# Layer 0's opening: transfers in another order, banks of its own, and twelve products of zeros

**Trace summary.** How to read it: one execution, slowest core, us unless ns; L and a number is a source line. 1 busy time by engine, 2 the same in 40 slices (tenths; PEclk the granted TensorE clock), 3 DMA queues, 4 the chain that set the end, 5 groups by cost and what they waited for, 6 DMA issues and landing times.

```text
span 243.3 us, 5412 instructions; the slowest of 8 cores (236.7 to 243.3 us)
## 1 busy us (share of the span) xinstructions
PE 214.4 (88%) x2125; PEld 180.8 (74%) x2125; DVE 130.1 (53%) x273; ACT 116.3 (48%) x256; POOL 104.8 (43%) x102
## 2 busy tenths in 40 slices
PE   0579999788999998989867999999988999989695
PEld 0426778455877788877757899989978898878694
DVE  2115658984564399355563446876434558745401
ACT  2300164314241408546825567677376776671730
POOL 5001605481111556635674375245766563235400
PEclk9999999999999999999996899999999999999999
DMA  6997741202266565644262222223724222225001
GB/s 137 293 352 197 203 131 36 97 2 66 107 123 125 156 164 155 197 148 129 100 205 87 86 89 89 89 103 117 222 92 168 86 89 89 89 89 174 3 0 43
DMA packets 10697, 29.96 MB, mean 123 GB/s; under 512 B 2352, under 2 KB 3248, under 8 KB 10416
## 3 DMA queue, kind: packets, MB, share of 16 engines
q1 hardware_dynamic: 10528, 29.09, 40.6%
q0 software_dynamic: 144, 0.52, 0.8%
HBM read 29.35 MB, written 0.26 MB: 122 GB/s over the span
## 4 chain that ended last, share of the span: by engine, by line
PE 54%; DVE 16%; DMA 7%; ACT 7%; issue 6%; POOL 5%; DVEq 4%; SPq 1%; ACTq 0%; POOLq 0%
PE ps L424 50%; DMA first_area<-in_lora 5%; DVE first_area L1229 4%; POOL w_lo L1523 3%; DMA raw<-in_qow 2%; DVEq L1224 2%; PE ps L853 2%; DVE second_area L1167 1%; POOL rs L1455 1%; PE ps L429 1%; ACT w_hi L1130 1%; ACT probs L1044 1%; SPq L369 1%; ACT spread L1117 1%; PE ps L638 1%
## 5 line engine op out<-in xcount | busy, mean ns | idle before, releaser
L1523 POOL TENSOR_TENSOR w_lo<-raw,w_hi 128x512 fp32r<-128x512 f32 x54 | 69.1, 1297 | 52.1 <-ACT w_hi L1130 52.1
L1130 ACT CAST w_hi<-raw 128x512 fp32r<-128x512 f32 x54 | 32.3, 623 | 10.7 <-DMA raw<-in_qow 3.6
L424 PE MATMUL ps<-first_area 128*128 128x256 f32 (+4 forms) x100 | 24.5, 444 | 2.4 <-DMA first_area<-in_lora 1.3
L1516 POOL TENSOR_TENSOR vb<-vrow 128x256 f32<-128x256 f32 x16 | 11.7, 729 | 29.7 <-DVE v L1355 16.5
L424 PEld LDWEIGHTS ps<-first_area 128*128 128x128 f32 (+4 forms) x100 | 16.5, 206 | 9.7 <-issue 2.1
L1444 DVE SCALAR_TENSOR_TENSOR c_lo<-ps,consts_sb,spread 128x256 fp32r<-128x256 f32 x32 | 14.0, 478 | 9.7 <-ACT spread L1117 9.7
L1097 ACT ACTIVATE second_area<-ps,consts_sb 128x256 f32<-128x256 f32 x32 | 13.4, 470 | 8.2 <-PE ps L424 8.2
L424 PE MATMUL ps<-v_hi,w_hi 128*128 128x256 f32 x80 | 14.9, 310 | 1.9 <-ACT v_hi L1066 1.7
L1117 ACT ACTIVATE spread<-ps,consts_sb 128x256 fp32r<-128x256 f32 x32 | 13.4, 470 | 6.4 <-PE ps L424 6.4
L424 PE MATMUL ps<-ctxT,kv_ring 128*128 128x256 f32 x56 | 16.1, 424 | 0.3 <-DMA kv_ring<-in_kvw 0.3
L1489 POOL TENSOR_TENSOR first_area<-first_area 128x512 f32<-128x512 f32 x8 | 10.1, 1270 | 12.8 <-ACT first_area L942 7.5
(11 more groups left out here) (175 smaller groups left out, 465.6 us busy)
## 6 DMA issues: line engine op xcount, KB each, us to landing
raw<-in_qow SPq DMA_DIRECT2D x16, 512.0 KB, 3.6
raw<-in_kvw SPq DMA_DIRECT2D x9, 512.0 KB, 4.9
vrow<-in_vrows SPq DMA_DIRECT2D x16, 256.0 KB, 4.1
kv_ring<-in_kvw SPq DMA_DIRECT2D x7, 512.0 KB, 4.2
first_area<-in_sq SPq DMA_DIRECT2D x1, 2048.0 KB, 19.3
raw<-in_fc SPq DMA_DIRECT2D x4, 512.0 KB, 3.5
second_area<-in_sq SPq DMA_DIRECT2D x1, 1024.0 KB, 10.4
consts_sb<-in_consts SPq DMA_DIRECT2D x1, 834.0 KB, 13.7
```

Of the source, the lines that this page charges most:

```text
L424: return pe.matmul(out, lhsT, rhs, start=start, stop=stop, **kw)
L1130: act.copy(w_hi[half][:, n % SPLIT_RING], raw_half(n, half)).then_inc(s[f"hi_made_{half}"], 1)
L1516: gp.tensor_tensor(vb[:, m % 2, :], vrow[:, 0, :], vrow[:, 1, :], ALU.subtract).then_inc(s["vb_made"], 1)
L1523: gp.tensor_tensor(w_lo[half][:, n % SPLIT_RING], raw_half(n, half), w_hi[half][:, n % SPLIT_RING].bitcast(F32), ALU.subtract)\
```

**Timings so far.**

| | us |
|---|---|
| device time, median of 3 (lowest to highest) | 245.25 (244.2 to 247.46) |
| device time of the profiled execution | 245.11 |
| its span on the slowest core | 243.3 |
| TensorE busy (share of the span) | 214.4 (88%) |
| VectorE / ScalarE / GpSimd busy | 130.1 / 116.3 / 104.8 |
| TensorE busy from 0 to 14 us | 4.04 |
| TensorE busy from 14 to 35 us | 20.15 |
| TensorE busy from 35 to 60 us (scans) | 22.23 |

**Task.**

```python
xn = _ln(x, ln1_w, ln1_b)
sx = _token_shift(xn, state[:, i1])          # state is ctx
xxx = jnp.tanh((xn + sx * maa_x) @ maa_w1).reshape(b, l, 5, 1, EXTRA_MAA)
xxx = jnp.matmul(xxx, maa_w2).reshape(b, l, 5, E)
x5 = xn[:, :, None] + sx[:, :, None] * (maa_stack + xxx)
w = jnp.exp(-jnp.exp(time_decay + jnp.tanh(x5[:, :, 1] @ decay_w1) @ decay_w2))
r = x5[:, :, 3] @ Wr.T
k = x5[:, :, 0] @ Wk.T
v = x5[:, :, 2] @ Wv.T
g = jax.nn.silu(x5[:, :, 4] @ Wg.T)
def step(s, rkvw):                           # a scan over 64 positions
    r_t, k_t, v_t, w_t = rkvw
    a = k_t[:, :, :, None] * v_t[:, :, None, :]
    out = jnp.einsum('bhk,bhkd->bhd', r_t, u * a + s)
    return (a + w_t[:, :, :, None] * s, out)
...
# layer 3, once for each of two attentions, 16 heads of width 128:
kh = (kv_in @ wk + bk).reshape(b, t, H, K)   # kv_in is ctx
vh = (kv_in @ wv + bv).reshape(b, t, H, K)
```

**Modification.** Transfers: the constants with the identity come second, the low-rank weights fourth, ahead of the first key and value weights; the first eight square weights are split in three (Wk and Wv, then Wr, later the other five); the other constants (834 KB with the folded weights) come later; `spread` is issued by GpSimd only once the low-rank weights have landed. Banks: `lora out 4` goes to B0, decay goes to B1, and so the waits on mixes for a free bank move or go. Order: `x` is transposed ahead of `ctx`, k comes ahead of `decay in`, the folded values after r. Six fp32 products of zeros, 128x256, stand at the front of TensorE, and six more between `ctx` and `lora in`; they write bank KB and nobody reads them. The strings are new for all engines.

```diff
+WARM_UP_PRODUCTS = 6
 TAKE = {
     "tensor":
-        "aakaaaakkaakaiaaaakrekrarerkrkrkrrkrerrkskseskksekkkskkkssskkbkbkbkkkbkkkkkkkkkbkbkbkbbbkbkkkkkkckkc"
+        "aaaaakaaaaakkaaaaakrkrkirearerkrrkrkrerkrkskskkskksekkkskkessskkbkbbkkbkkkkkkkkkbkbkkbkbbbkbkkkkkkkc"
...
     "gpsimd":
-        "aaaakekrkrrrrrrkrkkskkeewkxkwxxkwwkbkxwxkwxwxlxwxwkwxwxwwxwwxxwkxxwxlxwwxwxwkwxwxwwxxxxwlwx",
+        "adaaearkrkrrrkrrrekkkskkkwexwkkxwxkwbxkwxwxkwxkwlxxwwxwwxwxwwxxwkxxwxlwxwkxwxwwxwxwwxxxxwlwx",
...
-        LORA_OUT = (A1, R0, R1, A0, A1)
+        LORA_OUT = (A1, R0, R1, A0, B0)
...
             load(x_in, (xres[:], xt))
+            load(cols_in, (consts_sb[:, :FIRST_CONSTS], consts[:, :FIRST_CONSTS]))
             load(c_in, (cin, ct))
-            load(cols_in, (consts_sb[:, :FIRST_CONSTS], consts[:, :FIRST_CONSTS]))
+            load(lora_in, (lora_sb, lora))
             load_kv(0)
-            load(lora_in, (lora_sb, lora))
+            load(wkv_in, (wsq_a[:, 1:3], sq[:, 1:3]))
+            load(wr_in, (wsq_a[:, 0:1], sq[:, 0:1]))
+            load(s0_in, *((s0[:, c], s0_dram[:, c]) for c in HALVES))
+            load_kv(1)
             load(rest_in, (consts_sb[:, FIRST_CONSTS:], consts[:, FIRST_CONSTS:]))
-            load_kv(1)
-            load(wa_in, (wsq_a, sq[:, 0:SQ_A]))
-            load(s0_in, *((s0[:, c], s0_dram[:, c]) for c in HALVES))
+            load(wa_in, (wsq_a[:, 3:], sq[:, 3:SQ_A]))
             load_vrow(0)
             load(wb_in, (wsq_b, sq[:, SQ_A:]))
...
             def part_a():
+                yield "warm up"
+                pe.wait_ge(idle_made, 1)
+                for _ in range(WARM_UP_PRODUCTS):
+                    mm(ps[:, KB, 0:T], idle[:, 0:P], idle[:])
+                yield "x"
+                pe.wait_ge(cols_in, 16)
+                pe.wait_ge(VA.sem, VA.at("xn"))
+                turn_tiles(A1, xn).then_inc(PA.sem, PA.one("x"))
                 yield "ctx"
-                pe.wait_ge(cols_in, 16)
                 pe.wait_ge(c_in, 16)
                 turn_tiles(A0, cin).then_inc(PA.sem, PA.one("ctx"))
-                yield "x"
-                pe.wait_ge(VA.sem, VA.at("xn"))
-                turn_tiles(A1, xn).then_inc(PA.sem, PA.one("x"))
+                yield "stay warm"
+                for _ in range(WARM_UP_PRODUCTS):
+                    mm(ps[:, KB, 0:T], idle[:, 0:P], idle[:])
                 yield "lora in"
                 pe.wait_ge(lora_in, 16)
                 pe.wait_ge(AA.sem, AA.at("ctxT"))
...
-                    if i == MIX - 1:
-                        pe.wait_ge(VA.sem, VA.at("mixp 0"))
...
+                yield "k"
+                pe.wait_ge(wkv_in, 16)
+                pe.wait_ge(*mixed_at(MK))
+                to_channels(A1, W["Wk"], mix[:, MK]).then_inc(PA.sem, PA.one("k"))
                 yield "decay in"
-                pe.wait_ge(VA.sem, VA.at("mixp 3"))
                 pe.wait_ge(*mixed_at(MW))
                 for c in HALVES:
-                    last = mm(ps[0:DLORA, A0, 0:T], dw1[:, c, :], mix[:, MW, c, :], c == 0, c == 1)
+                    last = mm(ps[0:DLORA, B1, 0:T], dw1[:, c, :], mix[:, MW, c, :], c == 0, c == 1)
...
+            def part_d():
+                yield "spread"
+                gp.wait_ge(lora_in, 16)
+                gp.dma_start(spread[:], spread_rows).then_inc(spread_in, 16)
...
             def part_a():
+                yield "idle"
+                ve.memset(idle[:], 0.0).then_inc(idle_made, 1)
                 yield "in"
                 ve.wait_ge(x_in, 16)
```

More of the change, by code:

```diff
@@ L82 @@
     "tensor":
-        "aakaaaakkaakaiaaaakrekrarerkrkrkrrkrerrkskseskksekkkskkkssskkbkbkbkkkbkkkkkkkkkbkbkbkbbbkbkkkkkkckkc"
-        "kkckkkkckkckkkckkkkkklkqkklqkkplvqopqlvqolpqvlqlpovlpqvpoplvoovpkkkkvooklklkkkqkklqkpqlvqlpovlqopqlv"
-        "plqopvlqpvlovpovpovoollllllllllllll",
+        "aaaaakaaaaakkaaaaakrkrkirearerkrrkrkrerkrkskskkskksekkkskkessskkbkbbkkbkkkkkkkkkbkbkkbkbbbkbkkkkkkkc"
+        "kkcckkkkkkkckckckkkkkklkkkqkklqkplvqopqvlqolpqlvplqovpqlvpovlpovopovkkokklklkkkkqklqkkpqvlqlpovlqopq"
+        "lpvlqolvpqpvlovpopvovoollllllllllllll",
     "scalar":
-        "aaaaaskiaaaaekaeaessskeekesskbwkxbkkbwxwbxbbbkbwwkxxckcccwxkcwxkwxlxwqwlqwpxvlwqxpqvlqwxwlpqvqllpwvp"
-        "xqlvpxvplxkwvxpvwxwkxxlwqwlqxwpqlvwqkpxwvlqxplqwvllqpwvpxlqvplvpxvpwxxvxlwllll",
+        "aaaaakaaaakiaeeasekssskekssebwkebxkwkwbxbbbbkbxwkwxcxkwxccwcxckwkxlxwqwlqxpwvlqpwxqvwlqxplqwpvlkqwxv"
+        "lpvlpqvxwplvpxxvwxxwklwxwqlqxpwqlvwpqxwvlqklpxqwlvplqwxvlpqvplvpwxvxpvxxlwllll",
     "vector":
-        "aaaaaaaaeeakrrrrrrrrrrrrrrrrrrksasskssksssskkbbbkbbkbbbkbbkccckckclllklpllvplvplplvlppvlpvlvpkvvlllk"
-        "llpllpvllvpplvlkpplvpvlpvvvlllllll",
+        "aaaaeaaaaeaarrrrrrrrkrrrrrrrrrakrsksskssskssskbbbkbbkbbbkbbkcckcckclllklpllvplvplplvkplvplvpvlpvvlll"
+        "lklpllpvllvppkllvpplvpvlpvvvlllllll",
     "gpsimd":
-        "aaaakekrkrrrrrrkrkkskkeewkxkwxxkwwkbkxwxkwxwxlxwxwkwxwxwwxwwxxwkxxwxlxwwxwxwkwxwxwwxxxxwlwx",
+        "adaaearkrkrrrkrrrekkkskkkwexwkkxwxkwbxkwxwxkwxkwlxxwwxwwxwxwwxxwkxxwxlwxwkxwxwwxwxwwxxxxwlwx",
 }
@@ L191, in program @@
         inverse = sb("inverse", [P, ROWS])
+        idle = sb("idle", [P, T])
         inverse_T = sb("inverse_T", [ROWS, P])
@@ L299, in program @@
         mixed_values = ps[:, CB:CB + 2, 0:T].rearrange("p t (hd q) -> p t hd q", hd=2)
-        x_in, c_in, cols_in, rest_in, lora_in, wa_in, s0_in, spread_in, mask_in, wb_in, brow_in = (sem(n + "_loaded") for n in (
-            "x", "ctx", "first_constants", "other_constants", "lora", "weights_a", "states", "spread", "mask", "weights_b", "rows"))
+        x_in, c_in, cols_in, rest_in, lora_in, wkv_in, wr_in, wa_in, s0_in, spread_in, mask_in, wb_in, brow_in = (sem(n + "_loaded") for n in (
+            "x", "ctx", "first_constants", "other_constants", "lora", "weights_k_v", "weights_r", "weights_a", "states", "spread", "mask", "weights_b", "rows"))
         kv_in = [sem(f"kv_weights_loaded_{i}") for i in range(KV_RING)]
@@ L306, in program @@
         raw_in = [sem(f"raw_weights_loaded_{i}") for i in range(RAW_RING)]
+        idle_made = sem("idle_operand_made")
         ready, tg_made = sem("constants_made"), sem("gate_made")
@@ L316, in program @@
         DVE_ADDS = (1, 3)
-        PA = Steps(sem("tensor_a_steps"), ["ctx", "x", "lora in"] + [f"lora out {i}" for i in range(MIX)]
-                   + ["decay in", "k", "v", "decay out", "r", "g"])
-        AA = Steps(sem("scalar_a_steps"), ["ctxT", "xs", "th", "dl", "kT", "v hi", "decay e", "wsh", "rT", "vT", "gate tanh"])
+        PA = Steps(sem("tensor_a_steps"), ["x", "ctx", "lora in"] + [f"lora out {i}" for i in range(MIX)]
+                   + ["k", "decay in", "v", "decay out", "r", "g"])
+        AA = Steps(sem("scalar_a_steps"), ["xs", "ctxT", "th", "kT", "dl", "v hi", "decay e", "wsh", "rT", "vT", "gate tanh"])
         VA = Steps(sem("vector_a_steps"), ["xn", "z"]
@@ L490, in part_a @@
                 for m in HALVES:
-                    last = mm(chan(A0)[:, m, :], dw2[:, m * P:(m + 1) * P], dl)
+                    last = mm(chan(B1)[:, m, :], dw2[:, m * P:(m + 1) * P], dl)
                 last.then_inc(PA.sem, PA.one("decay out"))
                 yield "r"
+                pe.wait_ge(wr_in, 16)
                 pe.wait_ge(*mixed_at(MR))
@@ L497, in part_a @@
                 yield "g"
+                pe.wait_ge(wa_in, 16)
+                pe.wait_ge(VA.sem, VA.at("mixp 3"))
                 pe.wait_ge(*mixed_at(MG))
-                pe.wait_ge(AA.sem, AA.at("decay e"))
                 to_channels(A0, W["Wg"], mix[:, MG]).then_inc(PA.sem, PA.one("g"))
@@ L506, in part_i @@
                 pe.wait_ge(rest_in, 16)
+                pe.wait_ge(AA.sem, AA.at("decay e"))
                 mm(ps[:, B1, 0:P], w2l_sb[:, 2, :], w2l_sb[:, 3, :])
@@ L524, in part_r @@
                 yield "spread 0"
-                pe.wait_ge(rest_in, 16)
                 pe.wait_ge(spread_in, 16)
@@ L532, in part_r @@
                         yield "collect 0"
+                        pe.wait_ge(rest_in, 16)
                         pe.wait_ge(AA.sem, AA.at("vT"))
@@ L583, in part_e @@
                 yield "a"
+                pe.wait_ge(VA.sem, VA.at("mixp 4"))
                 pe.wait_ge(VE.sem, VE.at("cn"))
@@ L905, in part_a @@
             def part_a():
+                yield "xs"
+                act.wait_ge(PA.sem, PA.at("x"))
+                affine_turned(xs, A1, "ln1_w", "ln1_b")
+                act.wait_ge(PA.sem, PA.at("ctx"))
+                act.copy(xs[:, :, :, 0:1], seq2(chan(A0))[:, :, :, 1:2]).then_inc(AA.sem, AA.one("xs"))
                 yield "ctxT"
-                act.wait_ge(PA.sem, PA.at("ctx"))
-                act.copy(xs[:, :, :, 0:1], seq2(chan(A0))[:, :, :, 1:2])
                 for c in HALVES:
@@ L911, in part_a @@
                 last.then_inc(AA.sem, AA.one("ctxT"))
-                yield "xs"
-                act.wait_ge(PA.sem, PA.at("x"))
```

(15 more changed lines are left out.)

**Forecast.** The opening was taken as one chain, with TensorE at half pace until about 23 us. Gains of 3, 4 and 1.5 us made 8.5 at the first scan, counted as 7 overall: 238 us, predicted as 238.5, range 233.5 to 244.

**After the run.** The kernel now needs 3.2% less time.

The kernel after takes 238.31 us (median of 4 runs, 236.74 to 239.55) beside 245.64 us of the kernel before: ratio 0.9679, 95% interval 0.9625 to 0.9734. Its cores' spans are 232.7 to 236.7 us; before they were 236.7 to 243.3. The page after, of core 2, the slowest: span, then busy time of TensorE.

The account below looks back on a forecast made before the run.

Parts of the forecast that it names:

- The landing of the low-rank weights: In the opening, with fewer bytes queued up to their end, these weights would land near 9 us instead of 14.07.
- The start of `lora in`, 3 us gained: In the opening, the operand would hold `lora in`, ready near 11 us instead of 13.3 thanks to the earlier identity.
- The clock, 4 us gained: In the opening, zeros raise TensorE's clock: `lora in` takes 2 us instead of 3.92, later low-rank products and fillers some 2 less.
- The 5.1 us counted for six at the low pace: Right before `lora in`, the second six products of zeros would take 5.1 us if the clock stayed low.
- The work ahead of r, 1.5 us gained: Ahead of r, before the scans, a filler step (1.1 us) and the folding would leave the stretch, saving 1.5 us.
- The 1.5 us given back later: Behind the opening, moved work and later waits for transfers would cut the 8.5 us gain to 7.
- The way to slower that was named: In the opening, zeros fail to raise the clock and later transfers delay the scans: about 248 us; slower by over 2%, chance 0.04.

**Why the prediction was right in its total, and not in its terms.**

**The main cause of the outcome.** The opening of layer 0 ends 6.1 us earlier: the first scan begins at 28.1 us instead of 34.2 on the median core, and from there to the end it takes 206.4 us against 206.0. Three pieces make it up: `lora in`, TensorE's first product with the low-rank weights, begins 2.6 us earlier (13.6 to 11.0), takes 1.9 us less (3.9 to 2.0), and the stretch from its end to the first scan is 2.2 us shorter (17.3 to 15.0); medians of parts don't add up exactly. The largest part comes with the new order, its banks and its strings, which were tried together only: given to a kernel that has the new transfers and no zeros, they brought the first scan from 34.4 to 30.1 us and the time from 1.003 to 0.983 of before, and given to one with zeros (twelve in front instead of six) and the old transfers from 33.5 to 29.7 us and from 1.002 to 0.977. On top of that order the zeros moved the first scan by 2.0 us (0.983 to 0.968 of before) and the transfers by 1.7 us (0.977 to 0.968, with intervals that overlap); in the old order neither alone gained anything (1.002 and 1.003). The order alone was not run, nor were zeros and transfers together in the old order, so that both need it is shown for each by itself and not for the pair.

**The landing of the low-rank weights** was estimated near 9 us, from 14.07. It came at about 9.8 on the median core, from 13.2 (issue plus time to landing: 2.2 + 7.6 against 2.7 + 10.5), and at 10.5 at the latest. Right in kind, with a time to land of 7.6 us where 6.3 was worked out. Scaling by bytes counts only what lies ahead; that the transfers behind share the engines as well is the likely reason, and wasn't tried.

**The start of `lora in`, 3 us gained,** measured 2.6 on the median core. That its operand would hold it was right, but the reason given, the identity, is half of it: with the identity at 4.4 us and `ctx` still first, the operand was ready at 12.4 us against 13.1, and with `x` first at 10.6 to 10.8. The order of the two transposes, and of ScalarE's copies behind them, is what the early identity needed. The prediction named neither it nor `ctx`, which on the slowest core now ends the wait, at 8.70 us; the slowest core's `lora in` began at 13.31 us instead of 14.11, a gain of 0.8 us and not of 3.

**The clock, 4 us gained: the term that was mis-sized.** The step held that `lora in` and the products behind it would each give 2 us. It was read from one core, the slowest, whose low-rank outputs and fillers were slow too (18.9 us from the end of `lora in` to the first scan, where 17.3 is the median). Two of eight cores were like that; on two others `lora in` already took 2.08 us in the kernel before. Taking the zeros out of the changed kernel moved the first scan by 2.0 us on the median core, nearly all of it in `lora in` itself (3.9 us against 2.0). That the zeros would raise the clock, and that the second six would fit the wait, held on seven cores, where those six took 2.75 us against the 2.6 counted; on core 2 they took 3.82 us and held `lora in` by 1.5 us. The 5.1 us counted for six at the low pace is short too: by the 0.49 us an instruction of `lora in` it is 5.9. The Trainium skill's page "TensorE: Matmul & The Clock Gate", section "What's actually happening", calls the throttled state the default, which activity releases; by that, the trace agrees: 0.46 us an instruction in the front six, 0.23 in the second on core 0.

**The work ahead of r, 1.5 us gained,** measured 2.2, but not by the step named. No filler step left the stretch: three stand there before and after. It shortened by waits of 0.73, 0.26 and 0.42 us that are gone or filled, 0.6 us of folding and 0.3 from low-rank outputs in one piece. The filler step that vanished stood ahead of `lora in`, in idle time.

**The 1.5 us given back later** did not show as such: from the first scan to the end it took 206.0 us before and 206.4 after. The stretches after the first scan to layer 2's input grew by 2.0 us (1.3 and 0.7; that this is the moved work was not tried), and the entry to layer 3 shrank by 0.8 us, as TensorE waits 1.7 us there instead of 2.67; the remainder lies within the scatter of cores. The granted clock, which fell to 0.50 to 0.82 near 125 us on all eight cores before and on none after, is no visible part of it: from layer 3's first product on it takes 112.5 us before and 112.4 after. The prediction read no row behind the opening and missed what the new order of work does there. The new order of work behind layer 0 alone in the old kernel gave 1.000, though the clock no longer fell; with the old one under the new opening the kernel took 0.988 of before instead of 0.968. Why the old one loses that much stays open.

So 8.5 us less 1.5 gave 7, near the 7.3 measured, through an opening over-sized by 2.4 us (6.1 on the median core; 6.6 between the slowest ones, 36.95 to 30.34 us), and a give-back of 1.5 that was 0.5 at most. Two errors that cancel in part, and a measured time 0.8 us better than the profiled executions show (245.11 to 238.6 us is 6.5), brought the total that near: luck. The way to slower that was named, zeros that don't raise the clock, did not happen.

**What to carry to other kernels.**

Here products of zeros paid where TensorE waited for an operand anyway and the chain behind was TensorE work (1.5% of the time); put ahead of an instruction whose operand is ready, they hold it up, as in the old order, where `lora in` began 0.7 us later with zeros ahead of it and the time was 1.002 of before. Read a term from the median core and the slowest: with eight cores that share no data, what the slowest one shows (4 us of low clock) need not be what the others can gain (2 us). And an early transfer is worth only what the next step in order lets through: moved alone, the transfers gave 1.003, since `ctx`, not the identity, then stood first.

**What the runs showed of the hardware.**

The granted clock can't be read at the start of these traces. The kernel before shows 1.00 for 0 to 20 us, while `lora in` takes 0.49 us an instruction on six cores, and products of the same size 0.24 to 0.28 later; in a fall that was recorded (0.50 from 9 to 11 us on core 2 after) the two agree. The Trainium skill's page "TensorE: Matmul & The Clock Gate", section "Seeing it yourself", warns that the recorded clock events are not fully to be trusted, and wants the throttled time that a profile gives checked against what a cold engine should cost. By the first, the trace agrees. Durations of one form are the better witness here.

TensorE mostly, but not always, lost its clock around gaps of 2 to 3 us: the gap of 2.65 to 2.67 us ahead of layer 3 was followed by a low clock on all eight cores before, and with the front zeros alone the 2.1 to 2.6 us ahead of `lora in` by eight instructions that took 2.5 to 3.9 us. With the transfers alone in the old kernel core 1 kept 1.00 over 2.68 us at that entry, where its seven neighbours fell. Over the 1.69 to 1.72 us at the same entry after, all eight kept it. And with two shorter waits in a row core 2 after lost it (1.38 and 0.84 us) and core 4 kept it (1.56 and 0.74 us). So the length of a gap doesn't settle it in these traces.

When transfers land varies by core: the identity (by ScalarE's first read of its tensor) came between 5.6 and 9.8 us before, third in its queue, and between 4.0 and 4.5 us after, second. Between the fastest and the slowest core the spans lie 6.6 us apart before and 4.0 after in the profiled executions; in the other executions after it was 2.6 to 5.8 us, so that the earlier identity narrows them is not shown.
